# Queries' low parts made once per batch, weights' low parts in thirds, and a new order on every engine

### Which function is being tuned?

```python
def step(Sstate, xs):                     # one chunk of one head of the attention
    qi, ki, vi, gi = xs                   # gi: cumulated log decay
    q_g = qi * jnp.exp(gi) * scale
    k_g = ki * jnp.exp(-gi)
    A = jnp.einsum('bhid,bhjd->bhij', q_g, k_g) * tri
    o_intra = jnp.einsum('bhij,bhje->bhie', A, vi)
    o_inter = jnp.einsum('bhcd,bhde->bhce', q_g, Sstate)
    k_dec = ki * jnp.exp(g_last[:, :, None, :] - gi)
    S_new = Sstate * jnp.exp(g_last)[..., None] + jnp.einsum('bhcd,bhce->bhde', k_dec, vi)
    return (S_new, o_intra + o_inter)
# experts:  h = silu(x @ w_gate) * (x @ w_up);  y = h @ w_down;  weighted by the router
# MLP:      y = (silu(x @ w_gate.T) * (x @ w_up.T)) @ w_down.T
```

### What does the change do?

Three things change. The queries' low parts: ScalarE copies the high part of a whole batch's scaled queries, GpSimd subtracts it once per batch (`all_queries_lo`), and per tile GpSimd only masks the result; the masked copy `qb_raw` is gone. The low parts of each piece of the weights are made with three subtractions, one behind the other, of a third of the columns each; the semaphore is raised after the third. The order of steps in the lists of all engines is new, and with it the waits for PSUM banks; the second layer's `sums` of the first batch waits for two convolution steps fewer, and `stay_awake` (matmuls on constants) has one call more among the first projections.

```diff
-        with nc.sbuf_tensor("gla_qb_raw", [P, 2, HEADS, P], F32, side="right") as qb_raw:
-            pass
+        q_parts = [sb("q_hi", [P, SEQ], F32R), sb("q_lo", [P, SEQ], F32R)]
...
-                cols = slice(q * PIECE, (q + 1) * PIECE)
                 pool.wait_ge(moe_hi, q + 1)
-                pool.tensor_tensor(w_moe[1][:, cols], w_moe[2][:, cols], w_moe[0][:, cols].bitcast(F32),
-                                   ALU.subtract).then_inc(moe_lo, 1)
+                for k in range(3):
+                    cols = slice(q * PIECE + k * PIECE // 3, q * PIECE + (k + 1) * PIECE // 3)
+                    last = pool.tensor_tensor(w_moe[1][:, cols], w_moe[2][:, cols], w_moe[0][:, cols].bitcast(F32), ALU.subtract)
+                last.then_inc(moe_lo, 1)
 
             def queries_lo(b, t):
-                pool.wait_ge(qf_v.sem, qf_v.at(b, 1))
+                pool.wait_ge(ql_p.sem, ql_p.at(b, 1))
                 pool.wait_ge(a_ps.sem, a_ps.at(b, t - 1))
-                pool.tensor_tensor(qb_raw[:, t % 2, :, :],
-                                   qf[:, b % 2, t * P:(t + 1) * P].unsqueeze(1).to_broadcast([P, HEADS, P]),
-                                   headmask[:, :].unsqueeze(2).to_broadcast([P, HEADS, P]), ALU.mult).then_inc(qb_p.sem, 1)
-                pool.wait_ge(qb_p.sem, qb_p.at(b, t + 1))
-                pool.wait_ge(qb_hi.sem, qb_hi.at(b, t + 1))
-                pool.tensor_tensor(qb[1][:, t % 2, :, :], qb_raw[:, t % 2, :, :],
-                                   qb[0][:, t % 2, :, :].bitcast(F32), ALU.subtract).then_inc(qb_lo.sem, 1)
+                pool.tensor_tensor(qb[1][:, t % 2, :, :],
+                                   q_parts[1][:, t * P:(t + 1) * P].bitcast(F32).unsqueeze(1).to_broadcast([P, HEADS, P]),
+                                   headmask[:, :].unsqueeze(2).to_broadcast([P, HEADS, P]), ALU.mult).then_inc(qb_lo.sem, 1)
+
+            def all_queries_lo(b):
+                pool.wait_ge(qh_act.sem, qh_act.at(b, 1))
+                pool.wait_ge(qb_lo.sem, qb_lo.at(b, 0))
+                pool.tensor_tensor(q_parts[1][:, :], qf[:, b % 2, :], q_parts[0][:, :].bitcast(F32), ALU.subtract)\
+                    .then_inc(ql_p.sem, 1)
...
+                for k in range(3):
+                    cols = slice(q * MLP_PIECE + k * MLP_PIECE // 3, q * MLP_PIECE + (k + 1) * MLP_PIECE // 3)
+                    last = pool.tensor_tensor(w_mlp[1][:, cols], w_mlp[2][:, cols], w_mlp[0][:, cols].bitcast(F32), ALU.subtract)
+                last.then_inc(mlp_lo, 1)
...
+            def all_queries_hi(b):
+                act.wait_ge(qf_v.sem, qf_v.at(b, 1))
+                act.wait_ge(ql_p.sem, ql_p.at(b, 0))
+                act.activation(q_parts[0][:, :], qf[:, b % 2, :], ACT.Copy).then_inc(qh_act.sem, 1)
...
-            BETWEEN = (10, 8, 8, 8, 8, 8, 8, 7)
+            BETWEEN = (10, 9, 7, 7, 8, 7, 8, 7)
...
-                pe.wait_ge(cv_v.sem, cv_v.at(b, CONV))
+                pe.wait_ge(cv_v.sem, cv_v.at(b, CONV if b else CONV - 2))
...
+            experts_lo(0, 0)
+            all_queries_lo(0)
             queries_lo(0, 0)
             queries_lo(0, 1)
             queries_lo(0, 2)
+            queries_lo(0, 3)
             outputs(0, 0)
-            queries_lo(0, 3)
             outputs(0, 1)
-            experts_lo(0, 0)
+            experts_lo(0, 1)
             norm(0, 0)
+            norm(0, 1)
             outputs(0, 2)
-            norm(0, 1)
-            experts_lo(0, 1)
+            experts_lo(0, 2)
+            experts_lo(0, 3)
+            all_queries_lo(1)
...
             gate_exp(0)
+            gate_log(0)
+            experts_hi(0, 0)
             values_out(0, 0)
-            gate_log(0)
+            decays(0)
             values_out(0, 1)
-            decays(0)
             gates(0, 0)
+            all_queries_hi(0)
...
             values_gates(0, 0)
+            project_queries(0)
+            stay_awake(10)
             values_gates(0, 1)
+            stay_awake(7)
             values_gates(0, 2)
-            project_queries(0)
-            stay_awake(7)
             project_keys(0)
```

More of the change, by code:

```diff
@@ L740, in _ @@
             outputs(3, 3)
+            norm(3, 2)
             weighted(3, 0, 2)
@@ L1319, in _ @@
+            gates(2, 1)
             decayed_queries(2, 1)
             gate(0, 1, 9)
+            decayed_queries(2, 2)
+            keys_to_tokens(2, 0)
+            gate_exp(3)
             hidden_hi(0, 1, 8)
+            unit_out(0, 0)
+            unit_ratio(1, 0)
+            gate(1, 0, 0)
+            hidden_hi(0, 1, 9)
+            outputs_hi(1, 3)
+            hidden_hi(1, 0, 0)
             squares(2, 0)
-            gates(2, 1)
+            values_out(3, 0)
+            gate(1, 0, 1)
@@ L1651, in _ @@
-            conv_silu(2, 4)
+            softplus(2)
+            mlp_gate(0, 0, 6)
+            tile_decay(1, 1, 0)
+            ssd_normalized(0, 2)
+            conv_last_tap(2, 3)
+            tile_decay(1, 1, 1)
+            conv_silu(2, 2)
+            mlp_hidden_hi(0, 0, 5)
+            mlp_gate(0, 0, 7)
+            conv_silu(2, 3)
+            mlp_hidden_hi(0, 0, 6)
+            tile_x(1, 2)
+            by_features_hi(1, 0)
+            ssd_normalized(0, 3)
+            tile_gate(1, 1)
@@ new lines, in _ @@
+            mlp_hidden_hi(0, 0, 7)
+            ssd_squares(1, 0)
+            conv_last_tap(2, 4)
+            tile_decay(1, 2, 0)
+            tile_b(1, 2)
+            mlp_unit_x_hi(0, 1)
+            tile_decay(1, 2, 1)
+            conv_silu(2, 4)
+            mlp_gate(0, 1, 0)
+            mlp_hidden_hi(0, 1, 0)
+            conv_last_tap(2, 5)
+            ssd_squares(1, 1)
+            mlp_gate(0, 1, 1)
+            tile_x(1, 3)
+            tile_gate(1, 2)
+            by_features_hi(1, 1)
@@ L1700, in _ @@
+            mlp_hidden_hi(1, 0, 4)
+            conv_last_tap(3, 2)
+            mlp_gate(1, 0, 5)
+            tile_decay(2, 2, 0)
+            mlp_hidden_hi(1, 0, 5)
             tile_x(2, 2)
-            mlp_gate(1, 0, 4)
-            conv_last_tap(3, 1)
+            mlp_gate(1, 0, 6)
+            conv_silu(3, 1)
+            by_features_hi(2, 0)
+            mlp_hidden_hi(1, 0, 6)
             ssd_normalized(1, 2)
+            ssd_squares(2, 0)
+            conv_last_tap(3, 3)
+            mlp_gate(1, 0, 7)
@@ L1749, in _ @@
-            conv_silu(3, 4)
-            tile_decay(3, 0, 0)
-            conv_silu(3, 5)
-            mlp_gate(1, 1, 6)
+            conv_last_tap(3, 5)
+            mlp_hidden_hi(1, 1, 4)
+            mlp_unit_out(1, 0)
+            mlp_gate(1, 1, 5)
+            tile_decay(3, 0, 0)
+            conv_silu(3, 4)
+            mlp_hidden_hi(1, 1, 5)
+            mlp_gate(1, 1, 6)
+            conv_silu(3, 5)
+            mlp_hidden_hi(1, 1, 6)
+            by_features_hi(2, 2)
+            tile_gate(2, 3)
@@ new lines, in _ @@
+            mlp_hidden_hi(2, 0, 0)
+            mlp_gate(2, 0, 1)
+            ssd_squares(2, 3)
+            mlp_hidden_hi(2, 0, 1)
+            tile_b(3, 1)
+            mlp_gate(2, 0, 2)
+            tile_decay(3, 1, 0)
+            by_features_hi(2, 3)
+            mlp_gate(2, 0, 3)
+            mlp_hidden_hi(2, 0, 2)
+            mlp_hidden_hi(2, 0, 3)
+            ssd_normalized(2, 2)
+            tile_x(3, 1)
+            mlp_gate(2, 0, 4)
+            tile_gate(3, 0)
+            tile_decay(3, 1, 1)
@@ L2372, in _ @@
-            hidden(0, 1, 7)
-            hidden_lo(0, 1, 6)
-            mean_squares(1, 3)
+            hidden_lo(0, 1, 5)
+            hidden(0, 1, 6)
+            queries_hi(2, 2)
+            unit_x_lo(1, 0)
+            hidden_lo(0, 1, 6)
+            split_x(3)
+            mean_squares(1, 3)
+            hidden(0, 1, 7)
+            outputs_lo(1, 2)
+            hidden(0, 1, 8)
+            hidden_lo(0, 1, 7)
+            masked(2, 0)
+            hidden(0, 1, 9)
             gated(1, 3)
-            unit_x_lo(1, 0)
+            gate_min(3)
@@ L2388, in _ @@
+            unit_combine(1, 0)
+            hidden(1, 0, 1)
+            new_state(2, 0)
+            outputs_lo(1, 3)
+            hidden_lo(1, 0, 0)
             gated(2, 0)
-            hidden(1, 0, 0)
-            statistics(1, 2)
+            gate_sums(3)
             mean_squares(2, 0)
+            hidden(1, 0, 2)
+            queries_hi(2, 3)
+            unit_sum(0, 1)
+            queries(3)
+            hidden_lo(1, 0, 1)
+            masked(2, 2)
+            hidden(1, 0, 3)
             residual(1, 3)
-            hidden(1, 0, 1)
@@ L2495, in _ @@
             hidden_lo(2, 0, 4)
-            outputs_lo(3, 0)
-            gated(3, 1)
-            hidden(2, 0, 6)
+            hidden(2, 0, 6)
+            unit_x_lo(2, 1)
+            hidden_lo(2, 0, 5)
+            gated(3, 1)
+            mean_squares(3, 1)
+            new_state(3, 1)
+            hidden(2, 0, 7)
+            hidden_lo(2, 0, 6)
+            masked(3, 2)
+            outputs_lo(3, 0)
+            unit_route(2, 1)
```

(318 more changed lines are left out.)

2187 lines of the change are left out of this document (988 added, 1199 removed).

### Where does the old version spend its time?

One profiled execution on the slowest core, in us unless ns is written; L12 is line 12 of the kernel. 1 busy time (PEld: TensorE's weight loads), 2 busy tenths in 40 slices (PEclk: granted clock), 3 DMA queues, 4 the chain that ended last, 5 costly groups with the idle time before them and its releaser, 6 DMA issues.

```text
span 684.7 us, 13258 instructions
## 1 busy us (share of the span) xinstructions
PE 628.6 (92%) x4384; PEld 565.9 (83%) x4384; DVE 486.3 (71%) x1075; ACT 444.0 (65%) x842; POOL 338.5 (49%) x383
## 2 busy tenths in 40 slices
PE   6778999999999989999988998999999998999993
PEld 5557889898998988887866787888897997989993
DVE  3688777877678565657779977877668687575643
ACT  4775574577645454468778887987597686646442
POOL 1567754745175524422468886546454366462101
PEclk9997999999999999999999999999999999999997
DMA  8510201010101010301040000000000000000000
GB/s 277 202 33 1 94 1 63 1 63 2 63 1 63 1 63 2 140 32 62 1 185 0 1 1 1 1 1 1 16 1 17 1 1 17 17 1 1 17 16 31
DMA packets 12738, 25.62 MB, mean 37 GB/s; under 512 B 4256, under 2 KB 9728, under 8 KB 11392
## 3 DMA queue, kind: packets, MB, share of 16 engines
q1 hardware_dynamic: 12304, 24.76, 10.3%
q10 hardware_dynamic: 368, 0.03, 0.0%
HBM read 22.62 MB, written 2.16 MB: 36 GB/s over the span
## 4 chain that ended last, share of the span: by engine, by line
PE 63%; DVE 15%; issue 9%; ACT 7%; POOL 3%; DMA 2%; ACTq 0%; DVEq 0%; POOLq 0%
PE gla_ps L77 13%; PE gla_ps L79 12%; PE gla_ps L78 12%; PE gla_ps L3322 6%; PE gla_ps L3143 5%; PE gla_ps L3256 3%; DVE ssd_cv L2128 3%; DVE ssd_m L2146 2%; PE gla_ps L3246 1%; DVE gla_cum L1932 1%; POOL moe_hf L552 1%; PE gla_ps L3038 1%; PE gla_ps L3239 1%; DVE gla_e_neg L1928 1%; PE gla_ps L3265 1%
## 5 line engine op out<-in xcount | busy, mean ns | idle before, releaser
L552 POOL TENSOR_TENSOR moe_hf<-moe_hf,moe_spread 128x256 f32<-128x256 f32 x64 | 51.1, 800 | 114.9 <-DVE moe_hf L2064 100.1
L77 PE MATMUL gla_ps<-x_hi,w_moe_hi 128*128 128x256 f32 x320 | 94.7, 296 | 4.6 <-issue 3.9
L79 PE MATMUL gla_ps<-x_hi,w_moe_lo 128*128 128x256 f32 x320 | 90.5, 283 | 0.0
L78 PE MATMUL gla_ps<-x_lo,w_moe_hi 128*128 128x256 f32 x320 | 90.5, 283 | 0.0
L77 PE MATMUL gla_ps<-mlp_x_hi,w_mlp_hi 128*128 128x256 f32 x256 | 76.7, 300 | 2.6 <-issue 1.8
L1049 ACT ACTIVATE moe_hs<-gla_ps 128x256 f32<-128x256 f32 x80 | 30.7, 383 | 65.3 <-PE gla_ps L79 64.6
L78 PE MATMUL gla_ps<-mlp_x_lo,w_mlp_hi 128*128 128x256 f32 x256 | 72.8, 284 | 0.0
L79 PE MATMUL gla_ps<-mlp_x_hi,w_mlp_lo 128*128 128x256 f32 x256 | 72.7, 284 | 0.0
L77 PEld LDWEIGHTS gla_ps<-x_hi,w_moe_hi 128*128 128x128 f32 x320 | 61.0, 191 | 11.3 <-issue 9.2
L2064 DVE TENSOR_TENSOR moe_hf<-gla_ps,moe_hs 128x256 f32<-128x256 f32 x80 | 33.9, 424 | 40.6 <-ACT moe_hs L1049 37.0
L78 PEld LDWEIGHTS gla_ps<-x_lo,w_moe_hi 128*128 128x128 f32 x320 | 61.1, 191 | 0.7
(11 more groups left out here) (296 smaller groups left out, 2142.1 us busy)
## 6 DMA issues: line engine op xcount, KB each, us to landing
moe_spread<-kept SPq DMA_DIRECT2D x8, 1024.0 KB, 4.7
w_moe_raw<-in_w_moe SPq DMA_DIRECT2D x4, 960.0 KB, 8.7
w_mlp_raw<-in_w_mlp SPq DMA_DIRECT2D x1, 3072.0 KB, 10.2
gla_xT<-in_xT SPq DMA_DIRECT2D x4, 512.0 KB, 4.3
x_tokens<-in_x SPq DMA_DIRECT2D x1, 2048.0 KB, 16.9
out_x<-moe_acc SPq DMA_DIRECT2D x8, 256.0 KB, 2.1
w_ssd_raw<-in_w_ssd SPq DMA_DIRECT2D x1, 1288.0 KB, 8.4
w_ssd_out_raw<-in_w_ssd_out SPq DMA_DIRECT2D x1, 512.0 KB, 3.2
```

What stands on the lines that cost most here:

```text
L77: pe.matmul(out, a[0], b[0], start=start, stop=False)
L78: pe.matmul(out, a[0], b[1], start=False, stop=False)
L79: return pe.matmul(out, a[1], b[0], start=False, stop=stop)
L552: pool.tensor_tensor(hf[:, j % 2, :], hf[:, j % 2, :], spread[:, j - SHARED, :], ALU.mult).then_inc(hw_p.sem, 1)
```

### What were the times without the change?

| what | value |
|---|---|
| median of 3 runs | 685.95 us (685.85 to 688.25) |
| profiled execution, its span | 686.41 us, 684.7 us |
| TensorE busy | 628.6 us (92%) |
| VectorE busy | 486.3 us (71%) |
| ScalarE busy | 444.0 us (65%) |
| GpSimd busy | 338.5 us (49%) |
| GpSimd, masked queries (L520), 16 instructions | 18.9 us, 1182 ns each |
| GpSimd, low parts of queries (L525), 16 instructions | 22.1 us, 1384 ns each |
| GpSimd, low parts of the experts' weights (L514), 4 instructions | 17.6 us, 4401 ns each |
| GpSimd, low parts of the MLP's weights (L635), 4 instructions | 14.6 us, 3657 ns each |

### What did the forecast say?

TensorE was taken to bound the kernel, busy 628.6 of 684.7 us. Early wait 4.2 and clock 5.1, plus 2.5 idle and 1.8 clock at 400 to 420, gave at most 13.6; half, 7 us, was expected: 679 us, range 671 to 687.

### Faster or slower?

New time over old: 0.964, so faster.

The changed kernel takes 662.87 us (median of 4 runs, 661.61 to 663.66), against 687.1 us before: ratio 0.964, 95% interval 0.960 to 0.9679. The profiled execution took 663.62 us, its span is 661.6 us.

What follows compares the result with a forecast made beforehand.

Steps and rivals of the forecast that it cites:

- a long GpSimd instruction holds VectorE up: At 34 to 68 us, VectorE's 0.7 us addition takes 4.79 us, ending within 0.6 us of GpSimd's 1,920-column subtraction.
- where the gain lies: At 34 to 68 us, 4.2 us of wait and 5.1 of clock; at 400 to 420, 2.5 idle and 1.8 clock.
- VectorE getting in between the thirds: Beside the weights' low parts, the hold should shrink with thirds of about 1.5 us, if VectorE gets in between them.
- a way to slower: VectorE does not get in between thirds that follow each other at once; part of the strongest way to 690 us.
- that nothing is to be had where experts and MLP units run: Where experts or MLP units run, TensorE hardly stops; gains lie where it does stop and where its clock falls.
- the order as a risk: First weight quarter ahead of queries delays first products, new order opens gaps later: 690 us; slower had chance 0.13.
- the MLP's weights: At 400 to 420 us, the last MLP quarter beside a 3.35 us VectorE operation gains: 2.5 us idle, 1.8 clock.
- the queries' 17 us less of GpSimd: Queries' low parts cost GpSimd 41 us, 24 after; with GpSimd 49% busy, the saving matters only as fewer collisions.

### Why was the prediction wrong?

**The main cause.** The new order took away waits of TensorE in the stages that look full, the thirds kept GpSimd's holds of VectorE (a VectorE instruction that runs on until GpSimd's is over) short where that order puts the weights' low parts together, and order and lighter work were each worth about twice as much with the other. The new order of all engines alone took the kernel from 687.0 to 678.5 us; the lighter work of GpSimd alone (low parts of queries once per batch, low parts of weights in thirds) took it to 679.7; together it is 662.9, which is 24.2 us where the two apart make 15.8. The order on top of the lighter work is worth 16.9 us, twice what it is worth without it, and the thirds are worth 11.5 us in the new order, since with whole pieces in that order the kernel takes 674.4. Between the first and the last MLP unit's sum the new order alone cut TensorE's idle time from 8.5 to 0.4 us, and it is 0.4 in the changed kernel too; between the last expert unit's sum and the first MLP unit's, whole pieces left 9.1 us in the new order and thirds left 5.3.

**Named rightly: a long GpSimd instruction holds VectorE up.** Only one that reads does. With GpSimd's products replaced by fills that read nothing, a VectorE product of two SBUF operands took its 0.68 us beside a GpSimd instruction of 0.95; beside a reading one of 1.90 us it had taken 2.26. The Trainium skill, page "SBUF — State Buffer", section "Who interferes with whom", says that a VectorE instruction with two SBUF inputs contends with a GpSimd instruction that reads SBUF and not with one that only writes; the traces agree, with these numbers.

**Failed step: where the gain lies.** The prediction put up to 9.3 of its 13.6 us into 34 to 68 us (a TensorE wait of 4.2 us and 5.1 us for the clock that fell there). Little of it came: idle time in this stretch fell from 7.0 to 4.9 us and the granted clock rose from 0.85 to 0.90, but up to the first expert unit's sum TensorE's idle time fell only from 18.8 to 17.0 us, the clock was 0.94 instead of 0.95, since it now fell in 20 to 34 us too (0.88 there, 1.00 before), and the sum came at 111.7 us, after 109.6 before, with 31 more matmuls ahead of it. With GpSimd's lighter work alone, and as many matmuls as before, it came at 112.0. The prediction had counted on VectorE getting in between the thirds, and named the opposite as a way to slower. VectorE did get in, once per third: the first hold fell from 4.79 to 1.65 us, but GpSimd ran three thirds in a row, and the four cumulative sums that follow on VectorE took 4.22 instead of 1.80 us (1.69 and 1.60 for the first two, 0.43 each for the others). Addition and sums took 5.87 us where they had taken 6.59, and TensorE's wait became 3.15 us.

**Failed step: that nothing is to be had where experts and MLP units run.** The prediction said that TensorE hardly stops there. Before the change it stood still for 13.2 us among the experts and 15.2 us in the second layer, in waits of at most 2.5 us, which look small in a profile of 92% busy. After the change it is 7.6 and 5.8 us: 15.0 of the 17.0 us of idle time that went.

**Failed step: the order as a risk.** The prediction counted the new order only as a discount and as the way to slower. Alone it cut TensorE's idle time from 13.2 to 9.3 us among the experts and from 15.2 to 9.7 us in the second layer, and it did cost something where the prediction feared it, 1.7 us of idle time before the first expert unit, which the thirds gave back. About a third of its 16.9 us goes through GpSimd's products: with these cut to an eighth, old and new order are 11.5 us apart (667.9 and 656.4), 11.0 us of it idle time. Of that, 4.6 us lie between the first and the last MLP unit's sum, where VectorE's steps then took their undisturbed 0.70 and 0.42 us, so this part comes from where steps stand in the lists and not from holds. One case of it is shown: in the old order VectorE stopped three times, 6.9 us in all, for a store to land before a unit's sum, since each unit's sum reuses the buffer that the unit before is still sending out; TensorE waited 2.2 us behind one of these stops, and another put off the program's end by 1.7 us. In the new order the stops are gone. Another 4.0 us lie before the first expert unit's sum, where GpSimd's work on queries and weights was not cut, so that holds may be part of it. How the rest divides among the engines' lists was not tried.

**Right in mechanism, too small: the MLP's weights.** For 400 to 420 us the prediction counted up to 4.3 us, of idle time and of clock; there both went whole, 2.5 us of idle time to none and the clock from 0.91 to 1.00. Thirds were worth more than that: in the new order, thirds instead of whole pieces cut the second layer's idle time from 9.5 to 5.8 us and its length by 6.7 us (316.8 to 310.1). Whole pieces held VectorE steps of 0.42 and 0.68 us for 3.66 and 3.36 us, and thirds kept these two at 0.71 and 0.90; two waits of TensorE behind them, 2.3 and 2.2 us, became 0.7 us and none.

**Not settled.** The prediction gave the queries' 17 us less of GpSimd no gain of their own. In the new order with whole pieces, making their low parts per batch took the kernel from 678.5 to 674.4 us, with runs that overlap (676.3 to 681.6, and 672.5 to 678.7), so its size stays open. So does why TensorE was busy for 6.1 us less with 20 matmuls more; its mean granted clock was 0.982 instead of 0.978.

### What carries over to other kernels?

Add up TensorE's idle time by stage before calling a stage full: at 92% busy, dozens of waits of up to 2.5 us were 28 us here, more than the 18.8 us ahead of the first expert unit, where the gaps were plain to see. To split a long GpSimd instruction helped lone VectorE instructions beside it (3.90 to 0.85 us) and did little for a chain of them (6.59 to 5.87); so place it where VectorE's two-operand work is sparse. Judge lighter work and order together, for each was worth about half as much alone as on top of the other (7.3 and 15.6 us, 8.5 and 16.9). When one engine's work changes, a fixed order on all engines is worth working out again.

### What did the runs show of the hardware?

A hold does not show as idle time: it shows as a longer VectorE instruction, so the same 1,075 instructions took 486.3 us before, 462.3 after and 444.8 with the fills. Cumulative sums, which read two SBUF tensors, are held like products: four took 4.22 us beside GpSimd's thirds and 1.80 free of them. Between two GpSimd instructions that follow each other at once VectorE gets in, and its next instructions are held again: the addition that started beside the first of three thirds took 1.65 us, the first two sums behind it 1.69 and 1.60, and the last two, when the thirds were over, 0.43 each. Thirds are not free on GpSimd either: twelve of the experts' took 20.9 us, where four whole pieces took 17.6 before; how much of this is the split itself and how much collisions was not told apart.
